# A four-layer transformer kernel on one core: another rank, and other durations, for the list that orders every engine's work

## The edit

The pieces, their instructions, their dependences and their buffers are as before. The inputs of the planner change in three ways.

1. The rank gets `ORDER.get(name, 0)`: one fixed offset for each *kind* of piece (the same for all 32 visits), from a table of some 230 entries. Most are under 50 in size; a few are far larger than the time that a visit's chain takes. LEAD goes from 12 to 39.5.
2. The durations of the pieces are moved, most of them down by 0.01 to 0.12, some up.
3. The hops now differ by direction: 0.24 from TensorE, 0.16 to TensorE and before a bank that comes free, 0.07 between the others; before, 0.22 from TensorE and 0.07 elsewhere.

```diff
-ACT_256, ACT_BIAS, ACT_SBUF, ACT_1024, ACT_VALUES, ACT_TABLE = 0.36, 0.45, 0.42, 0.96, 1.2, 1.3
-DVE_256, DVE_PTR, DVE_1024, DVE_MASK, DVE_SMALL = 0.36, 0.42, 1.16, 1.24, 0.2
-HOP, PE_HOP, LEAD = 0.07, 0.22, 12.0
+ACT_256, ACT_BIAS, ACT_SBUF, ACT_1024, ACT_VALUES, ACT_TABLE = 0.34, 0.43, 0.42, 0.95, 1.08, 1.3
+DVE_256, DVE_PTR, DVE_1024, DVE_MASK, DVE_SMALL, DVE_TWO = 0.36, 0.42, 1.195, 1.24, 0.16, 0.95
+HOP, TO_PE_HOP, PE_HOP, LEAD = 0.07, 0.16, 0.24, 39.5
+ORDER = {
+    "in": -43.5, "x in": -11.5, "pen": -25.5, "cen0": -19.5, "var0": 39,
...
+    "rexp0": 91.5, "route0": 12, "pr0": 1.5, "spread0": 1.5, "h1": -37.5, "pre1": 555,
+    "silu1": -11, "h2": -8.5, "silu2": 23.5, "pre3": -15, "silu3": 3, "g0": 1,
+    "tanh0": 111, "e0": -147, "r0": 78, "e1": 33, "r1": -12, "e2": -4, "r2": -16,
+    "x0": 188, "cen1a": 28.5, "sq1a": -2.5, "var1a": -54.5, "scale1a": -55.5,
...
+    "km2s": 5.5, "v2s": 256, "s2s": -119, "sub02s": -23, "turn02s": 2, "exp02s": 7.5,
+    "sub12s": 40, "turn12s": -13.5, "exp12s": -42, "rec2s": 7.5, "oT2s": -31.5,
+    "k2x": 72.5, "km2x": 101, "v2x": -366, "vb2x": -13.5, "p2s": -8.5, "x2s": 99.5,
...
+    "scale3m": -20.5, "h03m": -23, "f13m": 42.5, "h13m": 38.5, "y3m": 34, "x3": -2,
+    "out": 20.5, "rows": 39, "store": 35, "load": -23,
+}
...
-        rank = {p.name: p.name[0] * LEAD - left[p.name] for p in pieces}
+        rank = {p.name: p.name[0] * LEAD - left[p.name] + ORDER.get(p.name[1], 0.0) for p in pieces}
...
-                    start = max(start, ends[a][1] + (PE_HOP if ends[a][0] == "pe" and p.engine != "pe" else HOP if ends[a][0] != p.engine else 0.0))
+                    start = max(start, ends[a][1] + self.hop(ends[a][0], p.engine))
...
-                    start = max(start, bank_free[b] + (HOP if holder[b] else 0.0))
+                    start = max(start, bank_free[b] + (TO_PE_HOP if holder[b] else 0.0))
...
+    def hop(source, engine):
+        return 0.0 if source == engine else PE_HOP if source == "pe" else TO_PE_HOP if engine == "pe" else HOP
...
-                put(G, "xn" + tag, "dve", 2 * DVE_256 + HOP, lambda dve: dve_norm(dve, G, tag, shift, dst), "rstd" + tag, "scale" + tag)
+                put(G, "xn" + tag, "dve", DVE_TWO, lambda dve: dve_norm(dve, G, tag, shift, dst), "rstd" + tag, "scale" + tag)
...
-                put(G, f"sub{c}" + tag, "dve", (3 if masked else 2) * DVE_1024, lambda dve, c=c: dve_scores(dve, G, tag, c, masked),
+                put(G, f"sub{c}" + tag, "dve", (3.7 if masked else 2 * DVE_1024), lambda dve, c=c: dve_scores(dve, G, tag, c, masked),
-                put(G, f"turn{c}" + tag, "pe", 8 * PE_TURN, lambda pe, c=c: pe_turn_probs(pe, G, tag, c), f"sub{c}" + tag, takes=[((tag, "pT", c), 2)])
+                put(G, f"turn{c}" + tag, "pe", 8 * 0.109, lambda pe, c=c: pe_turn_probs(pe, G, tag, c), f"sub{c}" + tag, takes=[((tag, "pT", c), 2)])
...
-                put(G, f"h{h}" + tag, "act", 2 * ACT_BIAS, act_h, f"f{h}" + tag, gives=[(tag, "h", h)], table=TANH_TABLE if L == 2 else GELU_TABLE)
+                put(G, f"h{h}" + tag, "act", 0.78, act_h, f"f{h}" + tag, gives=[(tag, "h", h)], table=TANH_TABLE if L == 2 else GELU_TABLE)
...
-            put(G, "lg0", "pe", 0.6, lambda pe: pe_route(pe, G), "ev0", takes=[(("0", "lg"), 1)])
+            put(G, "lg0", "pe", 0.8, lambda pe: pe_route(pe, G), "ev0", takes=[(("0", "lg"), 1)])
...
-                put(G, f"silu{k}", "act", 0.2 + 0.212 * n_h, lambda act, k=k: act_hidden0(act, G, k), f"pre{k}", table=SILU_TABLE)
+                put(G, f"silu{k}", "act", 0.12 + 0.2 * n_h, lambda act, k=k: act_hidden0(act, G, k), f"pre{k}", table=SILU_TABLE)
...
-                put(G, f"r{e}", "dve", DVE_PTR + (DVE_256 + HOP if e else 0), lambda dve, e=e: dve_expert0(dve, G, e), f"e{e}", "spread0",
+                put(G, f"r{e}", "dve", DVE_PTR + (0.53 if e else 0), lambda dve, e=e: dve_expert0(dve, G, e), f"e{e}", "spread0",
```

More of the change, by code:

```diff
@@ L197, in __init__ @@
         self.span = max(free.values())
+    @staticmethod
+    def hop(source, engine):
+        return 0.0 if source == engine else PE_HOP if source == "pe" else TO_PE_HOP if engine == "pe" else HOP
     @staticmethod
@@ L971, in norm @@
                 put(G, "scale" + tag, "dve", DVE_256, lambda dve: dve_scale(dve, G, tag, scale, dst), "sq" + tag, gives=[cen])
-                put(G, "xn" + tag, "dve", 2 * DVE_256 + HOP, lambda dve: dve_norm(dve, G, tag, shift, dst), "rstd" + tag, "scale" + tag)
+                put(G, "xn" + tag, "dve", DVE_TWO, lambda dve: dve_norm(dve, G, tag, shift, dst), "rstd" + tag, "scale" + tag)
             elif tag == "0":
-                put(G, "xn" + tag, "dve", 2 * DVE_256 + HOP, lambda dve: dve_norm0(dve, G), "rstd" + tag, gives=[cen])
+                put(G, "xn" + tag, "dve", DVE_TWO, lambda dve: dve_norm0(dve, G), "rstd" + tag, gives=[cen])
             else:
@@ L1101, in dve_out0 @@
                 dve.tensor_tensor(G.x[:], G.x[:], G.wide[:, 15, :], ALU.add).then_inc(*tick("dve", ("x", n, "0")))
-            put(G, "x0", "dve", 2 * DVE_256 + HOP, dve_out0, f"r{NE - 1}", "gate0")
+            put(G, "x0", "dve", DVE_TWO, dve_out0, f"r{NE - 1}", "gate0")
         def put_visit(G):
```

## The computation

```
layer 0:  nx = layernorm(x); evidence = softmax(nx Wq (ctx Wk)^T / sqrt(128)) (ctx Wv)
          h_e = silu([nx, evidence, cond] W1_e + b);  routed = sum_e softmax(router)_e (h_e W2_e + b)     (3 experts)
          x += sigmoid(silu([...] Wg1) Wg2) * (routed Wo + bo)
layers 1, 2, 3, each:
          x += gate * proj(attention of 16 heads of 8 features over modulated layernorm(x))
          x += proj(attention over the context: q from layernorm(x), k and v from the context)
          x += gate * fc2(gelu(fc1(modulated layernorm(x))))                       (512 hidden features)
```

## Baseline

| | us |
|---|---|
| median of 3 runs | 2806.82 |
| lowest, highest of them | 2805.95, 2817.15 |
| the profiled execution's own time | 2816.98 |
| its span, first to last instruction | 2815.2 |
| PE busy in the span | 2544.6 (90%) |
| DVE busy | 2204.7 (78%) |
| ACT busy | 1906.7 (68%) |
| mean granted TensorE clock | 0.984 of full speed |

### Profiler output for the unedited kernel

How to read it: one execution, slowest core, us unless ns; L and a number is a source line. 1 busy time by engine, 2 the same in 40 slices (tenths; PEclk the granted TensorE clock), 3 DMA queues, 4 the chain that set the end, 5 groups by cost and what they waited for, 6 DMA issues and landing times.

```text
span 2815.2 us, 76312 instructions
## 1 busy us (share of the span) xinstructions
PE 2544.6 (90%) x32150; PEld 1948.2 (69%) x32150; DVE 2204.7 (78%) x3752; ACT 1906.7 (68%) x3901; POOL 0.2 (0%) x4
## 2 busy tenths in 40 slices
PE   4989999999998999989999899989999898998997
PEld 3766777667766777667777667766777666776665
DVE  3788887788778887778877888777887778768785
ACT  2666667766676667767677666776667776777765
POOL 0000000000000000000000000000000000000000
PEclk9999999999999999999999999999999999999999
DMA  6100000000000000000000000000000000000000
GB/s 125 35 2 2 2 19 18 13 2 4 24 13 11 2 7 20 16 8 2 13 18 18 2 2 13 24 13 2 2 13 24 13 2 2 11 15 9 2 2 9
DMA packets 57963, 37.63 MB, mean 13 GB/s; under 512 B 20192, under 2 KB 52768, under 8 KB 57632
## 3 DMA queue, kind: packets, MB, share of 16 engines
q1 hardware_dynamic: 49120, 32.72, 4.1%
q10 hardware_dynamic: 8512, 0.03, 0.2%
HBM read 28.44 MB, written 4.29 MB: 12 GB/s over the span
## 4 chain that ended last, share of the span: by engine, by line
PE 59%; DVE 27%; ACT 8%; issue 3%; DMA 1%; DVEq 0%
PE pair L540 16%; PE pair L548 12%; PE pair L585 7%; DVE mx L731 7%; DVE wide L733 7%; PE pair L601 6%; PE pair L570 6%; PE pair L606 5%; PE pair L614 4%; DVE wide L727 3%; PE pair L555 2%; ACT vb L654 2%; ACT wide L661 2%; DVE xn L689 1%; DVE xn L691 1%
## 5 line engine op out<-in xcount | busy, mean ns | idle before, releaser
L585 PE MATMUL pair<-konst,wide 128*128 128x128 f32 x3072 | 404.5, 277 | 107.4 <-DVE wide L733 90.6
L661 ACT ACTIVATE wide<-pair 128x1024 f32<-128x1024 f32 x384 | 386.7, 1021 | 163.6 <-PE pair L585 162.3
L585 PEld LDWEIGHTS pair<-konst,wide 128*128 128x128 f32 x3072 | 347.6, 142 | 183.3 <-DVE wide L733 139.9
L731 DVE TENSOR_REDUCE mx<-pair 128x16 f32<-128x1024 f32 x320 | 389.3, 1216 | 49.3 <-PE pair L570 48.9
L733 DVE TENSOR_TENSOR wide<-pair,mx 128x1024 f32<-128x1024 f32 x320 | 391.8, 1224 | 10.9
L654 ACT ACTIVATE vb<-pair 64x128 f32<-64x128 f32 x768 | 207.6, 270 | 43.1 <-PE pair L555 26.5
L540 PE MATMUL pair<-wide,konst 128*128 128x256 f32 x704 | 218.4, 401 | 17.2 <-ACT wide L634 13.2
L570 PE MATMUL pair<-km,qT 32*64 32x256 f32 x6144 | 217.0, 390 | 17.6 <-DVE wide L733 7.1
L601 PEld LDWEIGHTS pair<-wide,vb 128*32 128x32 f32 x12288 | 183.9, 110 | 68.3 <-issue 29.0
L601 PE MATMUL pair<-wide,vb 128*32 128x64 f32 x12288 | 213.7, 221 | 11.0 <-ACT wide L661 9.2
L669 ACT ACTIVATE rec<-pair 128x256 f32<-128x256 f32 x192 | 73.7, 384 | 217.7 <-PE pair L606 217.3
(11 more groups left out here) (224 smaller groups left out, 4601.7 us busy)
## 6 DMA issues: line engine op xcount, KB each, us to landing
km<-probs_by_expert SPq DMA_DIRECT2D x32, 384.0 KB, 3.4
rows<-in_x_dram SPq DMA_DIRECT2D x32, 128.0 KB, 2.2
rows<-in_ctx_dram SPq DMA_DIRECT2D x32, 128.0 KB, 2.3
out_dram<-wide SPq DMA_DIRECT2D x32, 128.0 KB, 1.8
w0e<-in_L_xcond_e_w_dram SPq DMA_DIRECT2D x4, 384.0 KB, 5.7
w1fc<-in_L_xcond_fc_w_dram SPq DMA_DIRECT2D x2, 256.0 KB, 5.6
w2fc<-in_L_xcond_W_mlp_dram SPq DMA_DIRECT2D x2, 256.0 KB, 6.9
wide<-in_L_xcond_ffn_w_dram SPq DMA_DIRECT2D x2, 256.0 KB, 5.4
```

The source lines that it names most:

```text
L585: ins = pe.transpose(b[:, t:t + 128], G.ss[:, 2 * c + rr, a:a + 128], ident)
L661: act.activation(G.pT[:, :, 4 * c:4 * c + 4, :].rearrange("k p h q -> k p (h q)"), two_banks(name)[:].rearrange("k (p n) -> k p n", p=2), ...
L731: dve.tensor_reduce(top, heads(s), AX_X, ALU.max).then_inc(*tick("dve", ("max", G.n, tag, c)))
```

## Measured

Faster: a run takes 5.2% less time than it did.

The changed kernel takes 2663.82 us (median of 4 runs, 2659.28 to 2667.77) against 2810.71 us before (4 runs, 2805.95 to 2817.15): ratio 0.9475, 95% interval 0.9448 to 0.9503, 147 us less. The profiled execution took 2663.34 us, span 2661.5. That is inside the range (2620 to 2793) and inside the likeliest case (2640 to 2765), 43 us under the value given, so the gain was about one and a half times the 100 us that I forecast. The experiments further down show that the direction was right for a reason that I had not given.

What follows compares the result with a forecast made beforehand. TensorE bounds the kernel, busy 2544.6 of 2815.2 us. 2817 less 87 (rounds), 11 (first round), 17 (restarts), plus 10 (end), 5 (banks) gives 2717, or 2707 against the median; range 2640 to 2765, 8-in-10 2620 to 2793.

Steps and rivals of the forecast that it cites:

- What bounds the kernel: Whole kernel: TensorE carries the end; its 270.6 us of idle time are the most that reordering can win back.
- restarts: TensorE blocks starting behind a wait: each costs 0.17 us; a third of some 300 go, 17 us less (0 to 34).
- The rounds: Seven whole rounds, 352 to 2752 us: TensorE's idle share falls from 8.0% to 4.5%, 87 us less.
- Rival A: More gain than forecast: idle falls to 2% and half of the restarts go, 2623 us; below 2640, chance 0.12.
- the forecast's own 11: First round, 292 us from 60 to 352 us: gains in proportion to the later rounds, 11 us less.
- The durations: Planner's durations and hops: transposes wait 0.16 us less for the subtraction at 238 waits, 38 us; 30 taken, within the 87.
- LEAD: Visit spacing: 39.5 holds four visits a quarter chain apart, unlike work side by side, idle 4.6% instead of 8.0%.
- The offsets: Ranks on busy engines: small ones fine-tune; a later first expert's product saves 13 us by share, a held bank costs 5.
- rival B: Planner's gain stays in the planner, idle near 8%: 2807 within 14 us, chance 0.07; partial form 2765 to 2793, 0.11.
- The end: After the last rounds: visits further apart leave the last alone for longer, 10 us more (0 to 30).
- Table loads: ScalarE: 293 loads stay about the same, 280 to 310; 0 us taken, with -3 to +10.
- Rival C: Slower: TensorE's order puts transposes too close behind VectorE; 0.97 us per late block, 2857 us with 290 waits; chance 0.10.

Runs made afterwards that it cites:

- the six others: Six timetables sharing one, two or nearly all three of the changes (LEAD, durations and hops, offsets), against the kernel before: between 2835 and 3052 us.
- TensorE's order alone: Changed kernel with only TensorE's order kept; VectorE, ScalarE and SyncE planned anew without offsets and with LEAD 12: 3225.27 us, ratio 1.1469.

## Looking back

### Why the prediction was right, and where it was not

**What bounds the kernel: right.** TensorE carried the end, its idle time was the reserve, and no engine's work changed. The limit of 270.6 us of idle time held (111.9 went), but busy time gave more than the 17 us that I forecast for restarts: 41.8. TensorE's waits fell from 316 to 193, 39%, near the third that I took, and 123 x 0.17 = 21 us. The other 20 us are, by the estimate above, the term that I had left out, the granted clock, which the earlier trace rows show at 0.98 to 0.99 in the rounds before and which is 1.00 now.

**The rounds: right in kind, too small.** I let the idle share fall to 4.5%, because the fullest 100 us before had 4.6%; it fell to 2.2%. A busiest window of a worse order is no bound for a better one. (I also misread that window: it is not the one with most VectorE work. In the same list 600 to 700 us has 87.70 and 1300 to 1400 us 87.53 us of VectorE against its 86.88, with TensorE at 92.58 and 94.27.) This is the largest miss of the sum: 2208.55 us of busy time at 2.2% idle would have taken 2258 us, 142 less than 2400 and not 87. Rival A, with idle at 2%, had the rounds right; its 2623 is 41 us too low, 20 of them because the end lost 30 us for its 10, and because the stretch before, from which it took 18, gave little (35.8 to 31.4 us of idle time up to the fourth store; the forecast's own 11 fail in the same way).

**The durations: the step failed.** I expected 0.16 us less at each of 238 waits because the planner would know better when `sub` ends. The waits fell to 143, but the durations alone leave 218 of them and make the kernel 0.6% slower. They are not a correction that works by itself.

**LEAD: the step failed.** "39.5 is about a quarter of 140 and holds them a quarter of their chain apart" came true in the changed kernel and in the runs with LEAD 39.5 and 35 alone (not with 40 and the offsets). The consequence, that work of different kinds beside each other keeps TensorE fed, did not: with that spacing alone the kernel is 4.5 to 5.2% slower.

**The offsets: named too small.** I called them fine-tuning, with `r0` as an example. The wait for the probabilities did shrink from 47.3 us in 15 visits to 2.5 us in 3. But without the table the same durations and LEAD give 3052 us: in the sense of that comparison it carries 388 us. The extreme entries that I took as a sign against transfer (rival B) fit what the runs show, values that hit one timetable. What rival B missed is that the chip executes a timetable almost as planned: stores planned every 77.55 us come every 78.25, and a gain planned at 121 us is 147.

**What I left out: the plan itself.** I added up terms for the parts, and the runs show that LEAD alone and the durations alone lose. The planned spans, 2683 and 2562 us, were in the two kernels and give the sign and most of the size without any term. So the total came out within the range although two of its steps, LEAD and the durations, do not hold by themselves; in that respect the number is partly luck.

**The end: right in sign, too small.** 10 us of loss were forecast, within 0 to 30; it was 29.9 us of idle time more, with a slow clock on top.

**Table loads: right in what they cost, wrong in number.** There are 126 + 96 + 32 = 254 now, not 280 to 310: 39 fewer, 50 us, most of what ScalarE's busy time fell by (1906.7 to 1850.3), which I had expected unchanged within 1%.

**Rival C** did not happen in this timetable; each of the six others is slower than before, by 0.6 to 8.3%, though not by this mechanism alone (their transposes wait for the subtraction 215 to 282 times, against 238). Its mechanism, a queue that reaches VectorE's products too early, is the one that the trace shows with TensorE's order alone. My chance of 0.10 for slower came from the argument that both corrections of the durations point the right way, which the run with the durations alone does not bear out. The better reason was in the diff: a table of 204 numbers (not some 230, as I wrote ahead) to half a microsecond looks like the outcome of a choice among very many timetables. How it was found is not on record.

### What to carry to other kernels

A list planner's result depends on its priorities like a lottery: the same pieces gave 2639 to 3225 us here, and LEAD 40 for 39.5, a change of the priorities of all visits, cost 338 us. So don't reason about single priorities. Where such a planner orders the work, read the span that the planner itself works out: it put the eleven timetables here in their measured order, two that tie apart. Draw many, pick by that span, and measure the best few. An order found in that way holds when the times drift a little: of an unplanned 0.10 us for each block on VectorE more than half was absorbed, of 0.29 us on ScalarE two fifths. Look then at the stretches that a periodic timetable does not cover; other ranks for the last four visits brought some 16 us there.

### What the runs showed of the hardware

TensorE can be kept at 98% busy in the regular part (1923.44 of 1966 us) with four in-order engines coupled by semaphores and a mean granted clock of 1.00, where the kernel before had 92.0% at 0.98. A 128x64 copy ahead of a maximum is shown for 0.19 us on VectorE, but the maximum starts only 0.10 us after it: two neighbouring VectorE instructions that don't wait for each other overlap, and the sum of their durations overstates what an additional one costs. An additional 128x64 activation costs 0.26 us and, where the next waits for it by a semaphore, a step of 0.03 us. On ScalarE, at 70% busy, 57% of such time (110 us) reached the end; on VectorE, at 83% busy, 15 of 40 us. The delays differ in length as well (0.29 and 0.10 us), so the two shares are not a like comparison; but the less busy engine was not the one with more reserve.
